# Two groups a step in the drain, its arithmetic on VectorE, one pipeline of 24 groups behind, and GpSimd's gathers in pairs between the groups

**Profile.** One profiled execution on the slowest core, in us unless ns is written; L12 is line 12 of the kernel. 1 busy time (PEld: TensorE's weight loads), 2 busy tenths in 40 slices (PEclk: granted clock), 3 DMA queues, 4 the chain that ended last, 5 costly groups with the idle time before them and its releaser, 6 DMA issues.

```text
span 979.4 us, 23238 instructions
## 1 busy us (share of the span) xinstructions
PE 718.7 (73%) x6142; PEld 484.6 (49%) x6142; DVE 663.4 (68%) x1976; ACT 578.4 (59%) x1313; POOL 547.7 (56%) x895
## 2 busy tenths in 40 slices
PE   3279899888888888888888888889888767424600
PEld 1135565555555655556555555656555456313500
DVE  6288899878787878887778887877886443131323
ACT  1247788766677877777777766778665643202400
POOL 7122266565455555555666766567665556673255
PEclk9569999999999999999999999999998986657855
DMA  2635555546456666666668666766654455544842
GB/s 70 176 83 137 140 134 145 129 129 161 108 160 166 158 163 179 156 170 172 175 162 199 178 161 169 172 164 169 169 159 123 109 163 171 161 127 136 249 117 76
DMA packets 189568, 147.98 MB, mean 151 GB/s; under 512 B 20612, under 2 KB 173924, under 8 KB 189444
## 3 DMA queue, kind: packets, MB, share of 16 engines
q1 hardware_dynamic: 119876, 98.18, 39.5%
q10 hardware_dynamic: 61376, 31.53, 11.4%
q0 software_dynamic: 8192, 16.79, 6.4%
HBM read 84.91 MB, written 60.95 MB: 149 GB/s over the span
## 4 chain that ended last, share of the span: by engine, by line
PE 42%; issue 14%; DVE 13%; DMA 8%; ACT 8%; POOL 4%; ACTq 4%; SPq 4%; another core or an unknown queue 2%; POOLq 0%; DVEq 0%
PE mx_ps L1674 9%; PE st_ps L1709 7%; PE o_ps L1723 6%; DVE negmax L1301 4%; PE st_ps L1815 4%; DMA k_aug<-k_d 4%; PE misc L1655 3%; POOL yg L817 3%; DMA k_d<-parts 2%; ACT pr L1000 2%; ACTq L1048 2%; PE st_ps L1801 2%; PE misc L1732 2%; ACT xsT L1036 2%
## 5 line engine op out<-in xcount | busy, mean ns | idle before, releaser
L1301 DVE TENSOR_REDUCE negmax<-mx_ps 128x2 f32<-128x512 f32 x512 | 341.2, 687 | 84.4 <-PE mx_ps L1674 59.4
L1000 ACT ACTIVATE pr<-st_ps 128x512 f32<-128x512 f32 x512 | 290.0, 596 | 63.8 <-PE st_ps L1709 48.5
L1674 PE MATMUL mx_ps<-k_aug,q_aug 126*128 126x256 bf16 x1024 | 203.3, 284 | 52.0 <-DVE negmax L1301 27.7
L1709 PE MATMUL st_ps<-q_aug,k_aug 128*128 128x256 bf16 x1024 | 182.2, 281 | 14.3 <-ACT xsT L1036 9.1
L817 POOL DMA_INDIRECT yg<-ys_d,gidx x128 | 126.1, 985 | 74.1 <-issue 35.5
L1723 PE MATMUL o_ps<-pr,v_aug 128*32 128x256 f32 x2048 | 141.2, 394 | 34.2 <-issue 33.9
L802 POOL DMA_INDIRECT xs_d<-h,slot x128 | 129.4, 1011 | 65.9 <-DVE slot L1404 34.2
L1674 PEld LDWEIGHTS mx_ps<-k_aug,q_aug 126*128 126x128 bf16 x1024 | 81.2, 99 | 146.0 <-issue 137.8
L1709 PEld LDWEIGHTS st_ps<-q_aug,k_aug 128*128 128x128 bf16 x1024 | 100.0, 103 | 50.1 <-issue 34.1
L1723 PEld LDWEIGHTS o_ps<-pr,v_aug 128*32 128x32 f32 x2048 | 56.3, 110 | 83.8 <-issue 63.5
L1006 ACT ACTIVATE oT<-o_ps 128x256 f32<-128x256 f32 x128 | 49.0, 382 | 59.3 <-remote 39.9
(11 more groups left out here) (156 smaller groups left out, 1226.3 us busy)
## 6 DMA issues: line engine op xcount, KB each, us to landing
ys_d<-ys_sb ACTq DMA_DIRECT2D x72, 256.0 KB
xs_sb<-xs_d SPq DMA_DIRECT2D x228, 64.0 KB
q_aug<-q_d SPq DMA_DIRECT2D x64, 192.0 KB
mod_o<-mod_d SPq DMA_DIRECT2D x32, 256.0 KB
bias_p<-bias_d SPq DMA_DIRECT2D x32, 200.0 KB
q_d<-parts SPq DMA_DIRECT2D x32, 192.0 KB
k_d<-parts SPq DMA_DIRECT2D x32, 192.0 KB
k_aug<-k_d SPq DMA_DIRECT2D x64, 96.0 KB
```

What stands on the lines that cost most here:

```text
L1000: nc.scalar.activation(pr[:, h % PR], st_ps[score_bank(b, h)][:], ACT.Exp, scale=SCALE).then_inc(exp_d, 1)
L1301: v.tensor_reduce(negmax[:, :, h], mx_ps[h % 2][:], AX.X, ALU.max, negate=True).then_inc(mx_d, 1)
L1674: last = t_.matmul(mx_ps[h % 2][:, qc], q_aug[b.par][0:MROW, h, qc * P:(qc + 1) * P], k_aug[b.par][0:MROW, h, :], start=True, stop=True)
L1709: last = t_.matmul(st_ps[score_bank(b, h)][:, kc], k_aug[b.par][:, h, kc * P:(kc + 1) * P], q_aug[b.par][:, h, :], start=True, stop=True)
```

**Old kernel.**

| | us |
|---|---|
| time, median of 3 runs (976.61 to 982.91) | 981.69 |
| the profiled execution's own time | 981.52 |
| its span | 979.4 |
| TensorE busy (matmuls) | 718.7 |
| VectorE busy | 663.4 |
| ScalarE busy | 578.4 |
| GpSimd busy | 547.7 |
| GpSimd, 128 indirect gathers of `yg` | 126.1 |
| GpSimd, 128 indirect scatters to `xs_d` | 129.4 |

**Task.**

```python
x = x + ga * attention(layernorm(x) * (1 + ca) + sa)
h = layernorm(x) * (1 + cb) + sb
rw = softmax(h @ router_w.T)             # 8192 tokens x 32 experts
vals, idx = top_k(rw, 2)
y = sum(w * (h @ expert_weights[e]) for w, e in zip(vals, idx))   # for each token
x = x + gb * y
```

**Change tried.** The drain's steps 35, 36 and 37 hold two groups of the fourth chunk each instead of four, and steps 38 and 39 none. Its other nine groups stand with the fifth chunk's 15 in one list, `BEHIND`, which all engines work through after the last step. In the drain all arithmetic of GpSimd goes to VectorE, where it stands in another order with the rest, and the orders of ScalarE and TensorE are changed too. Behind the last step GpSimd issues its gathers two at a time, and waits for one more group's products after each pair while groups are left. The functions moved to VectorE are those of GpSimd, with the engine's name replaced; three of the ten are shown, and the others are `x_plus_bias`, `scale_wo`, `less_largest`, `chosen_ranks`, `keep_index`, `keep_weights` and `keep_slot`.

```diff
-PS, PD = 2, 4
+PS, PD = 2, 2
...
-    groups, g, free = {}, 0, 0
+    groups, g, free, behind = {}, 0, 0, []
     for k in INNER:
         k.base, at, local = g, max(k.start, free), 0
-        while local < k.groups:
+        while local < k.groups and at < DRAIN + 3:
             n = min(PS if at < DRAIN else PD, k.groups - local)
             groups[at] = (k, [(g + i, local + i) for i in range(n)])
             g, local, at = g + n, local + n, at + 1
-        k.end = free = at
+        assert k is INNER[-1] or local == k.groups
+        behind += [(k, g + i, local + i) for i in range(k.groups - local)]
+        g += k.groups - local
+        k.end = free = at if local == k.groups else STEPS
     LAST.base = g
+    behind += [(LAST, g + i, i) for i in range(LAST.groups)]
     combined, n = {}, 0
     for s in range(STEPS):
         if n < LAST.lo and s > chunk_of(n).end:
             combined[s] = n
             n += 1
-    return groups, combined
-
-
-GROUPS_IN, COMBINED_IN = schedule()
+    return groups, combined, behind
+
+
+GROUPS_IN, COMBINED_IN, BEHIND = schedule()
...
+                if DRAIN + 3 <= s < STEPS:
+                    for chunk, g, local in BEHIND[2 * (s - DRAIN - 3):2 * (s - DRAIN - 2)]:
+                        load_group(chunk, g, local)
...
-                if s == LAST.hi + 6:
-                    for local in range(XB):
-                        load_group(LAST, LAST.base + local, local)
...
-            stored = COMBINED - 2
-            for n in range(COMBINED, stored + FB):
-                final_loads(n)
-            for local in range(XB, LAST.groups):
-                load_group(LAST, LAST.base + local, local)
-                if local % 2 == 1:
+            stored = sum(at < STEPS - 2 for at in COMBINED_IN)
+            loaded = COMBINED
+            for i in range(XB, len(BEHIND)):
+                load_group(*BEHIND[i])
+                if i % 2 == 1 and loaded < stored + FB:
+                    final_loads(loaded)
+                    loaded += 1
+                elif i % 2 == 1:
                     final_store(stored)
-                    final_loads(stored + FB)
-                    stored += 1
+                    final_loads(loaded)
+                    stored, loaded = stored + 1, loaded + 1
             for n in range(stored, NB):
+                while loaded < min(n + FB, NB):
+                    final_loads(loaded)
+                    loaded += 1
                 final_store(n)
-                if n + FB < NB:
-                    final_loads(n + FB)
...
                 if s == DRAIN:
                     scatter(b7, 3)
-                x_plus_bias(b4)
-                scale_wo(b4)
-                keep_slot(b7)
-                keep_weights(b8)
-                chosen(b6)
-                keep_index(b6)
-                scale_ln2(b5)
-                shift_ln2(b5)
-                chosen_ranks(b6)
-                less_largest(b6)
                 gather_in(s, 0, 1)
                 for k in range(TOPK * TB):
                     scatter(b6, k)
@@ -880,8 +877,15 @@
             run(step)
 
 
+            done = BEHIND[0][1] + 2
             for n in range(COMBINED, NB):
-                gather(n, range(TOPK * TB))
+                for k in range(0, TOPK * TB, 2):
+                    gather(n, (k, k + 1))
+                    if chunk_of(n) is INNER[-1]:
+                        done = max(done, LAST.base - 1)
+                    if done < LAST.base + LAST.groups - 1:
+                        done += 1
+                        gp.wait_ge(ye_ps, done)
...
             def load_behind(g):
 
-                for chunk in CHUNKS:
-                    local = g + XB - chunk.base
-                    if shared(g + XB) and 0 <= local < chunk.groups and not (chunk is LAST and local < XB):
-                        load_half(chunk, g + XB, local)
+                places = [(GROUPS_IN[q][0], *group) for q in sorted(GROUPS_IN) for group in groups_of(q)] + BEHIND
+                if shared(g + XB) and g + XB < len(places):
+                    load_half(*places[g + XB])
 
...
                     rows_in(groups_of(s)[i][0])
-                    load_behind(groups_of(s)[i][0])
+                    if s < DRAIN:
+                        load_behind(groups_of(s)[i][0])
...
                 ln2_normalise(b5)
-                router_exp(b7)
                 group_in(s, 0)
                 on_transposed(b4)
                 group_in(s, 1)
+                h2_transposed(b5)
+                router_exp(b7)
                 group_back(s, 0)
-                h2_transposed(b5)
-                group_in(s, 2)
-                group_stored(s, 0)
                 norms_log(ahead, b0, b4)
                 norms_seed(ahead, b0, b4)
                 group_back(s, 1)
-                group_in(s, 3)
+                group_stored(s, 0)
                 group_stored(s, 1)
-                group_back(s, 2)
-                group_stored(s, 2)
-                group_back(s, 3)
-                group_stored(s, 3)
-                if s == LAST.hi + 6:
-                    for local in range(XB):
-                        load_half(LAST, LAST.base + local, local)
+                for g, _ in groups_of(s):
+                    load_behind(g)
 
             def step(s, *batches):
 
@@ -1160,15 +1157,14 @@
             run(step)
 
 
-            rows_in(LAST.base)
-            load_behind(LAST.base)
-            for local in range(LAST.groups):
-                g = LAST.base + local
-                if local + 1 < LAST.groups:
+            rows_in(BEHIND[0][1])
+            load_behind(BEHIND[0][1])
+            for i, (chunk, g, local) in enumerate(BEHIND):
+                if i + 1 < len(BEHIND):
                     rows_in(g + 1)
                     load_behind(g + 1)
                 rows_back(g)
-                store_group(LAST, g, local)
+                store_group(chunk, g, local)
...
+            @of_batch
+            def scale_ln2(b):
+                wait(dve, xh2_d, b.n + 1)
+                wait(dve, h2_d, b.n)
+                dve.wait_ge(h2a_d, b.n)
+                v.tensor_tensor(h2a[:], xh2[:], mod_o[:, b.par, 3:4, :].broadcast_to([P, TB, P]), ALU.mult).then_inc(h2a_d, 1)
+
+            @of_batch
+            def shift_ln2(b):
+                wait(dve, h2a_d, b.n + 1)
+                wait(dve, scat[b.par], 64 * b.nth)
+                dve.wait_ge(h2_d, b.n)
+                v.tensor_tensor(h2[:, b.par], h2a[:], mod_o[:, b.par, 2:3, :].broadcast_to([P, TB, P]), ALU.add).then_inc(h2_d, 1)
+
...
+            @of_batch
+            def chosen(b):
+                wait(dve, oh_d, b.n + 1)
+                wait(dve, rank_ps, b.n)
+                dve.wait_ge(mask_d, b.n)
+                v.tensor_tensor(mask[:], oh[:, 0], oh[:, 1], ALU.add).then_inc(mask_d, 1)
+
...
             def drain_step(s, ahead, b0, b1, b2, b3, b4, b5, b6, b7, b8):
 
-                router_sum(b8)
-                top_logits(b6)
-                router_inverse(b8)
-                top_experts(b6)
-                one_hot(b6)
+                if s == DRAIN:
+                    keep_slot(b7)
+                table_out(s)
                 for qc in range(TB):
                     denominator(b4, qc)
                 factor(b4)
                 for qc in range(TB):
                     gated_out(b4, qc)
+                top_logits(b6)
+                scale_ln2(b5)
+                shift_ln2(b5)
+                top_experts(b6)
+                one_hot(b6)
+                chosen(b6)
+                router_sum(b8)
+                router_inverse(b8)
+                keep_weights(b8)
+                scale_wo(b4)
+                x_plus_bias(b4)
                 ranks(b6)
                 add_counts(b6)
+                chosen_ranks(b6)
                 slot_number(b6)
                 residual(b4)
                 if b6 is not None and b6.n == NB - 1:
@@ -1571,15 +1654,17 @@
                         unit_table(LAST, k)
                 norms_stats(ahead, b0, b4)
                 norms_aggregate(ahead, b0, b4)
+                less_largest(b6)
+                logits_out(b5)
                 norms_newton_a(ahead, b0, b4)
                 norms_newton_b(ahead, b0, b4)
                 norms_newton_c(ahead, b0, b4)
                 norms_shift(ahead, b0, b4)
-                logits_out(b5)
+                keep_index(b6)
+                keep_slot(b6)
                 look_up_in(s)
                 if combined_in(s - 1) is not None:
...
                 table_turned(s)
                 transpose_out(b4, 1)
-                count_before(b6)
                 expert_rows(s, 0)
                 transpose_on(b4)
+                count_before(b6)
                 expert_rows(s, 1)
+                transpose_h2(b5)
+                project_out(b4)
                 expert_out(s, 0)
-                project_out(b4)
-                transpose_h2(b5)
-                expert_rows(s, 2)
+                logits(b5)
```

(82 more changed lines are left out.)

**Forecast.** The last batch's chain, a crowd of loads and the last groups with the tail were taken to set the end. Pipeline start 824, 79 us of groups and a 48.9 us tail give 952, plus 2: 954 us, range 934 to 973.

**Effect.** The edit saved 0.57% of the run time.

| | before | after |
|---|---|---|
| median of 42 runs each, us | 978.15 (970.58 to 988.88) | 974.48 (963.61 to 987.37) |
| ratio after to before, 95% interval | | 0.9943 (0.9922 to 0.9964) |
| the profiled execution's own time | 981.52 | 978.61 |
| its span | 979.4 | 976.7 |
| VectorE busy | 663.4 | 668.6 |

The kernel became 0.6% faster, 20 us short of the 954 that were forecast. The profiled execution after lies 4 us above its median, so only differences inside one trace are read from it.

What follows compares the result with a forecast made beforehand.

Steps and rivals of the forecast that it cites:

- three pieces in a row: Behind the attention in the kernel before: a 41 us chain, a load stand still until 893.8, then 48.9 us behind the groups.
- the last batch's chain: From the last ScalarE copy at 788.3 to the first scatter at 829.5, 41 us before; 36 us forecast after the change.
- a crowd of loads: The last region's loads, eight ScalarE issues taking 12.0 us from 862.8; the stand still until 893.8 was forecast to go.
- the tail: Behind the last groups, from 930.5 to 979.4: the write's landing, 28 gathers and the end; forecast unchanged at 48.9 us.
- The start of the pipeline: When the 24 groups behind the drain begin: forecast near 824 us, after 36 us for the last batch's chain.
- The pipeline's pace: Time per group for the 24 groups, with two gathers beside each: forecast 3.3 us rather than 2.63, 79 us in all.
- The way to the other side: Strongest case against the forecast: gathers delay loads even in pairs, 4.6 us a group, pipeline 110 us, kernel 985 us.

**Why the prediction was wrong: the stand still belonged to the row of transfers, and the change built a new one.**

**What bounds the stretch: half right.** I said that three pieces in a row set the end: the last batch's chain, a crowd of loads that stood for 31 us (862.8 to 893.8), and the last groups with the tail. The pieces were right, and so was the remark that GpSimd then did nothing but gathers. But I treated those 31 us as a piece that goes when the loads stand elsewhere. They belong to GpSimd's row: 32 indirect transfers from 847.9 to 889.4 us, with 0.3 us between most of them. With nothing changed in the old kernel but two gathers at a time and a wait for a group between, it took 958.3 us instead of 981.2, and the fifteen last groups were stored from 863.8 us on instead of 893.8.

**The start of the pipeline: the step that failed.** I put it near 824 us, 36 us behind the attention, because the steps hold fewer groups and the arithmetic left GpSimd. In the trace the last batch's first scatter comes as early as that, 38.1 us behind the last attention copy. But the 24 groups start only at 849 us, 25 us late. They wait for the last chunk's table, and two things lie between the scatter and its copy at 848.6. One I left out of the sum though the old trace had it (14.9 us there, from 829.5 to 844.4): with the row around it broken up, the table still came 7.5 us behind the first scatter. The other, 16 us by difference (848.6 - 824.9 = 23.7, less 7.5), is the row itself. The copy needs a signal of TensorE, whose work ended at 834.0 us, and gets it at 848.6, behind 24 indirect transfers (eight scatters and sixteen gathers of batches 12 to 16) without a gap above 0.54 us from 814.5 to 844.7 us. When the gathers around the last scatters were issued in pairs between groups, the table came 43.1 us behind the attention instead of 61.7, the last store 17.9 us sooner, and the kernel took 960.5 us instead of 974.5. When the gathers behind the last scatters only got a pause of 1.2 us before each, with no wait for another engine, the table came at 46.6. **This is the main cause of the small gain: the pairing worked behind the last step, and the drain kept the same fault, worse than before.** The table was 56.0 us behind the attention in the old kernel and is 61.7 now.

**The pipeline's pace: right in size, in part by luck.** 3.3 us a group were forecast for the 24 groups with gathers beside them, and they took (930.1 - 849.0) / 24 = 3.4. That holds a stand still of 6.5 us near 895 that I had not foreseen, where the gathers came twelve in a row again; without it the pace would be 3.1, better than forecast. A pair waits for a count of groups, and behind the one long wait for the fourth chunk's stores that count is already passed.

**The tail: right.** 48.9 us were forecast and 46.6 measured. The sum is then 954 + 25 + 2 - 2 = 979, the profiled execution's time; the median is 4 us lower.

**The gain of the parts.** Taking the pairing out of the changed kernel made it 24 us slower (998.3 us, 1.9% above the kernel before; interval 0.5 to 3.4%). So the pairing is worth 23 us in the old kernel and 24 in the new, and all the rest together costs 16 to 17 us by these medians; in the kernels without pairs the loss is clear of its interval, in those with pairs it is not (0.9943 against 0.9822, whose interval reaches 0.9969). Part of this cost is the nine groups moved out of the drain, where they ran beside the last batch's chain: with up to four groups a step again, three instead of nine moved, the kernel took 969.7 us, and the last store came 11 us sooner after the attention, though the table came 16 us later. With the arithmetic back on GpSimd it took 972.0 us, no more than with it on VectorE.

**The way to the other side.** I feared that gathers in pairs delay the loads, at 4.6 us a group. They did not: 3.4 were measured. The delay comes from rows, and I had seen the row and not priced it.

**What stays open.** What in the chip the row occupies was not found. The DMA engines were 40% busy during it, so their bandwidth is an unlikely answer. Whether the gaps count or only the mean rate of the transfers was not separated, since a pause changes both. How many transfers in a row it takes was not tried by itself; six in a row from 797.4 to 804.6 us already go with a product fetched 2.7 us late, and eleven with a stand still of 9.4 us. The nine groups of the fourth chunk wait for the last chunk's table by program order alone; whether moving TensorE's wait behind them helps was not run. ScalarE, which copies their rows, stood until 848.4 us too. Whether the old drain with all gathers in pairs would beat both kernels was not run either.

**What to carry to other kernels.**

Where GpSimd issues indirect DMAs, look for rows with nothing between them and compare the other engines' waits with the row's end. Break such rows with a pause or a wait for progress, and all of them: here the rows that were left brought stand stills of 6.5 to 19.7 us. Before work is moved out of a stage that waits, price it where it lands: behind the last table each of these groups cost 3.4 us. And follow the chain to what the next stage really waits for, here the table and not the first scatter.

**What the runs showed of the hardware.**

- While GpSimd issued indirect transfers in rows of 11 to 32, one every 1.25 us or so, signals of TensorE came late: its products, ready at 826.8 and 834.0 us, reached ScalarE and VectorE at 848.4 and 848.6. In five traces a long stand still ended 2 to 4 us behind the row's last transfer (844.7 and 848.4; 889.4 and 893.1; 930.5 and 934.3; 851.5 and 853.7; 889.4 and 891.5).
- The row does not stop everything. One product ready at 820.5 us, for which ScalarE had stood 5.7 us, reached it at 830.2, inside the row, and TensorE took up ScalarE's copy of it, ready at 830.8, at 831.0.
- Transfers 2.2 us apart did no such thing: the pipeline beside them kept 2.8 to 3 us a group.
- The queues of other engines slow down as well. In the old kernel's row ScalarE's queued instructions, register moves among them, took a step every 0.70 us from 866 to 892 us, against 0.33 us for a load's issue at 864.9. Its eight load issues took 12.0 us in a row and 7.0 us where the row ended while they ran. On SyncE a register move took 0.70 us in a row and 0.03 outside, a load's issue up to 1.39 and 0.34. The Trainium skill, page "DMA: Bandwidth & Descriptors", section "SWDGE vs HWDGE vs iDMA", says that DMAs issued by the hardware path of SyncE and ScalarE are immune to the interference that VectorE causes GpSimd's descriptor writing. That is another interference, which no run here tests; against this one, of GpSimd's row with their issues, these traces show that they are not immune.
